# Last group of count-matrix products in two halves, and output blocks turned as their ReLU pieces come

### Which function is being tuned?

```python
def _batchnorm(h, gamma, beta):
    mean = jnp.mean(h, axis=0)
    var = jnp.mean(jnp.square(h - mean), axis=0)
    return (h - mean) * jax.lax.rsqrt(var + BN_EPS) * gamma + beta

agg = jax.ops.segment_sum(x[src], dst, num_segments=N)
h = (1.0 + eps) * x + agg
h = jax.nn.relu(_batchnorm(h @ W1 + b1, g1, be1))
h = jax.nn.relu(_batchnorm(h @ W2 + b2, g2, be2))
x = _layernorm(x + (h + x), axis=-1)
```

### Which lines change?

The last pair of groups is taken out of the loop on TensorE and VectorE and written out. Its second group is done in two halves of 28 windows, 147 products of 224 columns each, into banks 1 and 2; VectorE adds each half when it is there, with offsets loaded seven at a time. The turning of an output block waits for the ReLU pieces that it reads, not for all of them. Blocks 0 and 1 keep their statistics in `weight`, since `stat` holds the scales that the ReLU still reads; from block 2 on VectorE waits for the last ReLU piece.

```diff
-        out_st = [a[:, u * 8 * EC:(u + 1) * 8 * EC] for a in (stat, weight) for u in range(2)]
+        out_st = [a[:, u * 8 * EC:(u + 1) * 8 * EC] for a, u in ((weight, 0), (weight, 1), (stat, 1), (stat, 0))]
...
-            with pe.Fori(0, AGROUPS // 2) as i:
+            def apply_group(u, b, lo, hi_w):
+                a3 = adj_s[u].rearrange("p (w c) -> p w c", c=WC)[:, lo:hi_w]
+                o = bank[b][:, 0:(hi_w - lo) * WIN].rearrange("p (w d) -> p w d", d=WIN)
+                for hi in range(NB):
+                    if hi % EC == 0:
+                        pe.wait_ge(sem("x1_split"), hi // EC + 1)
+                    for part_ in range(3):
+                        last = mm(o, x1s[:, (hi * 3 + part_) * P:(hi * 3 + part_ + 1) * P], a3[:, :, hi * WIN:(hi + 1) * WIN],
+                                  start=(hi == 0 and part_ == 0), stop=(hi == NB - 1 and part_ == 2))
+                last.then_inc(sem("group_made"), 1)
+
+            def apply_pair(i, last):
                 for u in range(2):
...
+                    pe.wait_ge(sem("agg_done"), (2 * i + u + 1) * PAIRS)
+                    if last and u == 1:
+                        apply_group(u, 1, 0, PAIRS // 2)
+                        apply_group(u, 2, PAIRS // 2, PAIRS)
+                    else:
+                        apply_group(u, u, 0, PAIRS)
+
+            with pe.Fori(0, AGROUPS // 2 - 1) as i:
+                apply_pair(i, False)
+            apply_pair(AGROUPS // 2 - 1, True)
...
-            pe.wait_ge(sem("relu_done"), 2 * len(CH))
             for c in range(NB // EC):
+                pe.wait_ge(sem("relu_done"), len(CH) + -(-(c + 1) * EC * P // 512))
...
-            with dve.Fori(0, AGROUPS // 2) as i:
+            def add_windows(g, b, lo, n, lot):
+                for q in range(n // lot):
+                    regs = load_regs(DVE_, column_i[:, bass.ds(g * PAIRS + lo + q * lot, lot)], NPAD - WIN)
+                    for j in range(lot):
+                        w = q * lot + j
+                        dve.wait_ge(sem("agg_done"), (g + 2) * PAIRS + lo + w)
+                        a = aggT[:, bass.ds(regs[j], WIN)]
+                        v.tensor_tensor(a, bank[b][:, w * WIN:(w + 1) * WIN], a, ALU.add).then_inc(sem("agg_done"), 1)
+
+            with dve.Fori(0, AGROUPS // 2 - 1) as i:
                 for u in range(2):
...
+                    dve.wait_ge(sem("group_made"), 2 * i + u + 1)
+                    add_windows(2 * i + u, u, 0, PAIRS, STRIDE)
+            dve.wait_ge(sem("group_made"), AGROUPS - 1)
+            add_windows(AGROUPS - 2, 0, 0, PAIRS, STRIDE)
+            for half in range(2):
+                dve.wait_ge(sem("group_made"), AGROUPS + half)
+                add_windows(AGROUPS - 1, 1 + half, half * PAIRS // 2, PAIRS // 2, PAIRS // 8)
...
-                dve.wait_ge(sem("relu_done"), (m + 1) * len(CH))
+                if m == 0:
+                    dve.wait_ge(sem("relu_done"), len(CH))
...
+                elif c >= 2:
+                    dve.wait_ge(sem("relu_done"), 2 * len(CH))
```

More of the change, by code:

```diff
@@ L1254, in _ @@
             pe.wait_ge(sem("windows_taken"), NV // 2 + 4)
-            with pe.Fori(0, AGROUPS // 2) as i:
+            def apply_group(u, b, lo, hi_w):
[9 more added lines that the diff above has]
+            def apply_pair(i, last):
                 for u in range(2):
-                    g = 2 * i + u
                     pe.wait_ge(sem(f"adj_loaded{u}"), 16 * (i + 1))
[L1259 to L1268, removed]
+                    pe.wait_ge(sem("agg_done"), (2 * i + u + 1) * PAIRS)
[7 more added lines that the diff above has]
+            apply_pair(AGROUPS // 2 - 1, True)
             pe.wait_ge(sem("agg_done"), NV + 2 * PAIRS)
@@ L1959, in _ @@
             dve.sem_inc(sem("agg_done"), 2 * PAIRS)
-            with dve.Fori(0, AGROUPS // 2) as i:
-                for u in range(2):
[L1962 to L1970, removed]
+            def add_windows(g, b, lo, n, lot):
[7 more added lines that the diff above has]
+            with dve.Fori(0, AGROUPS // 2 - 1) as i:
+                for u in range(2):
+                    dve.wait_ge(sem("group_made"), 2 * i + u + 1)
[5 more added lines that the diff above has]
+                add_windows(AGROUPS - 1, 1 + half, half * PAIRS // 2, PAIRS // 2, PAIRS // 8)
             for m, y in ((0, y1), (1, y2)):
```

### Where does the old version spend its time?

One profiled execution on the slowest core, in us unless ns is written; L12 is line 12 of the kernel. 1 busy time (PEld: TensorE's weight loads), 2 busy tenths in 40 slices (PEclk: granted clock), 3 DMA queues, 4 the chain that ended last, 5 costly groups with the idle time before them and its releaser, 6 DMA issues.

```text
span 4135.6 us, 87200 instructions
## 1 busy us (share of the span) xinstructions
PE 3140.4 (76%) x21401; PEld 2106.9 (51%) x21402; DVE 3042.6 (74%) x10761; ACT 1263.4 (31%) x1961; POOL 1707.2 (41%) x1758
## 2 busy tenths in 40 slices
PE   5986888788888888888888863756666666599993
PEld 3754655565555556565665543234444444355551
DVE  2568887777778777777777766899999999633335
ACT  3640111111111111111111110349898888400005
POOL 3015777777777777777777744000000000000000
PEclk9997988888888887878778875669999999899996
DMA  5342333333333333333333320002222222445431
GB/s 146 124 166 80 114 111 112 111 113 111 112 112 111 112 112 112 112 111 111 111 112 112 112 65 20 0 16 116 109 116 109 116 115 110 183 207 218 191 137 31
DMA packets 169391, 465.50 MB, mean 113 GB/s; under 512 B 57047, under 2 KB 90323, under 8 KB 167074
## 3 DMA queue, kind: packets, MB, share of 16 engines
q0 software_dynamic: 82336, 223.26, 18.7%
q1 hardware_dynamic: 80734, 236.21, 14.9%
q10 hardware_dynamic: 6116, 4.21, 0.5%
HBM read 335.87 MB, written 130.13 MB: 113 GB/s over the span
## 4 chain that ended last, share of the span: by engine, by line
POOL 32%; PE 25%; DVE 22%; issue 14%; ACT 2%; DMA 2%; DVEq 2%; ACTq 1%; SPq 1%; POOLq 0%
POOL arena L627 32%; PE psum L1266 11%; DVE arena L1943 10%; PE psum L1251 3%; DVE work L1939 3%; PE psum L986 2%; PE psum L1054 1%; PE psum L990 1%; PE psum L1102 1%; DVEq L389 1%; ACT work L695 1%; DVE work L1608 1%; PE psum L1204 1%; PE psum L998 1%; DVE acc L1633 1%
## 5 line engine op out<-in xcount | busy, mean ns | idle before, releaser
L627 POOL DMA_INDIRECT arena<-kvtab,work x1664 | 1592.6, 957 | 736.0 <-issue 505.1
L695 ACT ACTIVATE work<-psum 128x784 f16<-128x784 f32 (+4 forms) x986 | 709.0, 734 | 523.0 <-PE psum L1043 331.3
L1054 PE MATMUL psum<-Qsplit,work 128*128 x5028 | 684.5, 253 | 143.7 <-DVE work L1648 81.0
L1102 PE MATMUL psum<-work 128*128 128x136 f32 x3360 | 718.9, 348 | 38.1 <-DVE acc L1633 21.7
L1251 PE MATMUL psum<-arena,work 128*128 128x392 f16 x2400 | 514.0, 347 | 276.4 <-DVE arena L1943 178.9
L1054 PEld LDWEIGHTS psum<-Qsplit,work 128*128 128x128 bf16 x5028 | 499.5, 100 | 334.9 <-issue 199.1
L1102 PEld LDWEIGHTS psum<-work 128*128 128x128 f32 x3360 | 552.7, 231 | 146.2 <-DVE acc L1633 111.9
L1943 DVE TENSOR_SCALAR arena<-arena,keyslot 128x392 f16<-128x392 f16 x2400 | 581.1, 317 | 0.0
L1251 PEld LDWEIGHTS psum<-arena,work 128*128 128x128 f16 x2400 | 319.5, 144 | 471.0 <-issue 452.9
L1633 DVE TENSOR_TENSOR acc<-psum,acc 128x136 f32 x1680 | 487.6, 290 | 92.3 <-PE psum L1102 55.7
L1648 DVE TENSOR_TENSOR work<-arena,psum 128x512 f32<-128x512 f32 x416 | 275.1, 681 | 343.6 <-DMA arena<-kvtab,work 324.0
(11 more groups left out here) (340 smaller groups left out, 2446.3 us busy)
## 6 DMA issues: line engine op xcount, KB each, us to landing
adj_d<-work SPq DMA_DIRECT2D x112, 784.0 KB, 3.3
work<-adj_d SPq DMA_DIRECT2D x8, 5488.0 KB, 16.1
arena<-adj_d SPq DMA_DIRECT2D x8, 5488.0 KB, 15.6
arena<-kvtab,work POOLq DMA_INDIRECT x1664
kvtab<-work SPq DMA_DIRECT2D x49, 512.0 KB, 2.6
list_d<-work SPq DMA_DIRECT2D x420, 4.5 KB
work<-reset_d SPq DMA_DIRECT2D x104, 64.0 KB
work<-rec_d SPq DMA_DIRECT2D x105, 56.0 KB
```

What stands on the lines that cost most here:

```text
L627: return pool.indirect_dma_start(to, None, table, bass.IndirectOffsetOnAxis(ap=idx, axis=0))
L695: return act.activation(to, of, ACT.Copy, **kw)
L1054: last = mm(bank[Q_BANK[q]][:, j * P:(j + 1) * P], hotT[:, t * P:(t + 1) * P], Qsplit[:, bass.ds(regs[t] * (3 * P) + part * P, P)], start= ...
L1102: mm(bank[5 + t % RING // 2][:, t % 2 * 256:t % 2 * 256 + SUMW], hot_step((u + 1) % 2, t), rows3[:, t, 0:SUMW], start=True, stop=True).the ...
```

### How fast was the old version?

| | us |
|---|---|
| median of three runs | 4132.47 |
| the profiled execution's own time | 4137.38 |
| its span in the trace | 4135.6 |
| PE busy | 3140.4 (76%) |
| DVE busy | 3042.6 (74%) |
| ACT busy | 1263.4 (31%) |

### What was expected?

The prediction took the last group's adds on VectorE and the output to lie on the chain that sets the end: 4132.5 - 7 (adds) - 7.5 (output) = 4118.0 us, range 4111 to 4123.

### Faster or slower?

About level: a run takes 0.15% less time than it did.

The change took 4129.12 us (median of 20 runs, 4120.31 to 4138.02) against 4135.78 us before (20 runs, 4128.78 to 4142.8), a ratio of 0.9985, 95% interval 0.9978 to 0.9992. That is 6.7 us faster, 0.15%. The forecast was 4118.0 us with a gain of 14.5 us.

What follows compares the result with a forecast made beforehand.

Steps and rivals of the forecast that it cites:

- the sum for the adds: Last group on VectorE: 56 adds with one register load more end near 4048.2 instead of 4053.6, gaining 5.4 us.
- The limit: Last group: VectorE becomes the limit, holding the group before the last until about 4026; gain 5.4 us, not 11.
- The loop: Last two groups outside the loop, constant waits: if the 0.3 us add spacing shortens, up to 5 us more.
- The forecast's 7 us for the adds: Last group: 5.4 us from overlapping the halves, up to 5 us more from shorter add spacing; taken as 7 us.
- The products at half width: TensorE, last group: half-width products cost about half each, 78 ns apiece, although a weight load is recorded at 98 ns.
- The forecast's way to slower: TensorE, last group: weight loads no longer hide, 55.6 us instead of 27.8, kernel ends about 4142 us; slower 0.03.
- The output: Output blocks: turning starts after two ReLU pieces (1.4 us), not 13 (8.96 us); block 2 begins earlier, gaining 7.5 us.
- The starting point: Whole kernel: the time before the change was taken as 4132.5 us, from which the gains were subtracted.

### Why was the prediction half right?

The times of stages here come from one trace of each kernel. The adds' stage runs from the first add of the last-but-one group to the first product of the linear layers, the output's stage from the second layer's ReLU to the end.

**The main cause.** The change gained 6.7 us, and 14.5 was forecast, mainly because the offsets of the last group's windows are loaded into registers seven at a time instead of eight. A load of eight takes 0.60 us, one of seven 1.06 us at a start that is a multiple of 16 bytes and 1.62 to 1.64 us at the six others. VectorE waited 11.9 us for eight such loads; seven loads of eight at 0.60 us would have made 4.2 us. These 7.7 us ate most of what the overlap gave: the adds' stage fell only from 48.59 to 47.24 us. With halves of 32 and 24 windows, so that lots of eight fit, and everything else as in the change, it fell to 39.92 us, and the ratio of the whole time to before was 0.9966 (0.9953 to 0.9979) instead of 0.9985 (0.9978 to 0.9992).

**The step that failed** is the price of a register load in the sum for the adds. The forecast let the last group's 56 adds end 5.4 us earlier, with eight lots of seven instead of seven lots of eight, and priced a load of seven like one of eight, a gap of 0.77 us. Eight gaps at 0.77 us make 6.2 us; the eight loads of seven left 11.9. The kernel before loads no lot of seven, but its trace shows that such a load can be dear. Earlier in the kernel VectorE loads 13 neighbouring values at a time (count, shortest, median and longest ns, first and last start; DVEq is VectorE's sequencer):

```profile
L389 DVEq TENSOR_LOAD <-work x13: 1097/2943/2965, 2507.3 to 2572.1; - x13
```

Four of these took 1097 to 1107 ns and nine took 2943 to 2965 ns, and by the kernel's offsets the four are just those that start at a multiple of 16 bytes from the start of their table. At 2943/13 = 226 ns a value, seven would have been estimated at 1.58 us.

**The limit was named rightly.** The forecast said that VectorE would still be at the group before the last when the first half is ready, so that half a group of adds (11 us) would not come free. After the change the products of both halves were done at 4030.13 and the second half's adds began at 4037.08.

**The loop.** The forecast took 1.6 us more because the last two groups stand outside the loop, in case that shortens the spacing of the adds. The adds kept their pace of 0.3 us (2.24 us for eight, 2.25 us before); what fell is the gap at a load of eight, from 0.77 to 0.60 us. The forecast's 7 us for the adds were near what lots of eight give: 8.7 us (48.59 - 39.92), of which 6.3 us are VectorE's wait ahead of the last group (6.88 us before, 0.61 us with lots of eight) and most of the rest the shorter gaps. With lots of seven 1.4 us were left.

**The products at half width.** The forecast was that they cost about half each, and that held: 28.34 us for both halves, where a full group of the kernel before took 27.97 us. The forecast's way to slower, a last group of twice the length, did not come.

**The output.** The forecast was 7.5 us; the output's stage fell from 47.41 to 40.05 us, 7.4 us. Turning starts after two ReLU pieces (1.53 us) instead of 13 (8.96 us), and VectorE took most of the statistics of blocks 0 and 1 while ScalarE was still at the ReLU, as the forecast had it. With this part alone the kernel's ratio to before was 0.9984 (0.9974 to 0.9994), as with the whole change; with the halves alone it was 0.9996 (0.9987 to 1.0005). So nearly all of the measured gain is the output's.

**The starting point.** The three runs of before that were at hand were 3.3 us below the median of 20, which accounts for 3.3 of the 11.1 us between forecast and result. The other 7.8 us are gain that failed to come: 5.6 us in the adds by the traces (1.4 instead of 7), and 0.5 us in the linear layers, whose products took 12.89 us at a mean granted TensorE clock of 0.82 after and 12.35 us at 0.85 before. The rest, under 2 us, is not traced to a cause and is small against the spread of single executions.

### What carries over to other kernels?

Splitting work to overlap it must not break the size and start of the small transfers that each piece needs: 32 and 24 windows kept loads of eight offsets, 28 and 28 did not, and that alone decided about 7 us. When a loop's body is re-cut, every operation whose size or start changes needs a price of its own. Look for the same instruction at other sizes and starts anywhere in the trace, also far from the stage that changes: here 13 loads at 2507 to 2572 us held the price that the forecast lacked. What no row prices belongs in the range. Waiting for the pieces that a block reads, not for all of them, is worth having where the next engine idles, provided that what it writes is not still being read, as with the block statistics here.

### What did the runs show of the hardware?

A register load of eight neighbouring 4-byte values on VectorE took about 0.60 us where its start lay a multiple of 16 bytes from the group's first value, and 1841 to 1858 ns where it didn't (28, 56 or 84 bytes off, say; each group itself begins at a multiple of 16 bytes in the table). Loads of seven took 1056 ns at a good start and 1620 to 1640 ns at a bad one. The loads of the change (count, shortest, median and longest ns, first and last start), from 4022 on:

```profile
L389 DVEq TENSOR_LOAD <-arena x8: 1056/1622/1640, 4022.1 to 4046.2; - x8
```

and those of the kernel that loads eight for each lot of seven, in the same part:

```profile
L389 DVEq TENSOR_LOAD <-arena x8: 598/1843/1858, 4031.6 to 4055.9; - x8
```

The trace of the kernel before agrees at other counts on VectorE: 13 values took 1097 to 1107 ns at starts that are multiples of 16 bytes and 2943 to 2965 ns at the others, and 16 values, at starts that are multiples of 64 bytes, 1095 to 1126 ns.

An estimate from these: at a bad start a value costs 0.23 us, with seven (1622/7 ns), eight (1843/8 ns) and thirteen (2943/13 ns) alike, as though each were fetched by itself; at a good start eight cost 0.60 us together and sixteen 1.10 us. What does the fetching is not shown.

The Trainium skill, page "Runtime: NRT & Kernel Launch", section "Instruction fetch mechanics", gives a `TENSOR_LOAD` of registers about 200 ns per register, even in bulk; the page speaks of loads from HBM, where these read SBUF. The trace is near that figure at bad starts (0.23 us each) and not at good ones, where eight took 598 ns, 75 ns each.

Taking the adds out of the loop removed one register operation of 40 ns per add, left another of 46 ns, and left the pace of the adds at 0.3 us: the operation that went did not set the pace.
